# An mLSTM cell with experts: exponents of the decay matrix from two rounded products

### What does this kernel compute?

```python
ig, fg = gate_input @ ig_kernel + ig_bias, gate_input @ fg_kernel + fg_bias      # per head, of 4
cums = cumsum(log_sigmoid(fg))
log_D[s, t] = cums[s] - cums[t] + ig[t]        # t <= s, else -inf
max_log_D = max(log_D, axis=t)
D = exp(log_D - max_log_D)
C = (q @ k.T / sqrt(DH)) * D
normalizer = maximum(abs(C.sum(-1)), exp(-max_log_D))
h = C / (normalizer + 1e-6) @ v                # then normed per head, times a weight, added to x
...
xn = layernorm(layernorm(x)) * gamma + beta
abel_out = gelu(xn @ abel_w + abel_b)
w = softmax of the 2 largest of 8 logits
eo[e] = gelu(xn @ ew1[e] + eb1[e]) @ ew2[e] + eb2[e]        # hidden width 256
moe_out = sum_e w[e] * eo[e], then three products with expm(gens[i])
out = x + abel_out * (1 - gate) + moe_out * gate
```

### What does the change do?

The gate rows are split. ScalarE rounds the gate values (`avh`), GpSimd takes the rest (`avl` = `av` - `avh`) and scatters it to rows `ell` for each tile. `el`, `ell` and `er` are of the rounded type fp32r. The product `el` x `er` is then one of rounded operands, and a second one, `ell` x `er` over the 64 gate rows, adds the low part. `mx` is written rounded and read so everywhere (in `er` and in `mld`, from which exp(-max_log_D) comes). The lists of steps of all four engines are in another order; the number of warming products is the same (23).

```diff
-        mx = [sb(f"mx{i}", [P, S]) for i in range(len(NB))]
+        mx = [sb(f"mx{i}", [P, S], F32R) for i in range(len(NB))]
+        avh = [sb(f"avh{i}", [HALF, S], F32R) for i in range(len(NB))]
+        avl = [sb(f"avl{i}", [HALF, S]) for i in range(len(NB))]
         mld = [sb(f"mld{i}", [P, S]) for i in range(len(NB))]
-        el = sb("el", [P, TILES, 2, S])
-        er = [sb(f"er{i}", [P, NH, C, S]) for i in range(len(NB))]
+        el = sb("el", [P, TILES, 2, S], F32R)
+        ell = sb("ell", [HALF, TILES, 2, S], F32R)
+        er = [sb(f"er{i}", [P, NH, C, S], F32R) for i in range(len(NB))]
...
+            def gate_low(i):                                    # GpSimd
+
+                pool.wait_ge(s_avh, i + 1)
+                link.mark(("low", i), g.tensor_tensor(avl[i][:, :], av[i][0:HALF], avh[i][:, :].bitcast(F32), ALU.subtract))
+
+            def gate_rows_low(t):                               # GpSimd
+
+                i = batch_of(t)
+                link.need(("low", i))
+                pool.wait_ge(s_picks, i + 1)
+                g.tensor_tensor(ell[:, t], avl[i][:, :].unsqueeze(1).broadcast_to([HALF, 2, S]),
+                                beta[i][0:HALF, t - BATCHES[i][0], :].unsqueeze(2).broadcast_to([HALF, 2, S]), ALU.mult
+                                ).then_inc(s_ell, 1)
...
             empty_mask()                                        # GpSimd, order
-            empty_rows()
             empty_gates(0)
+            empty_gates(1)
...
+            fixed_delta(0)
+            gate_low(0)
+            gate_rows_low(0)
+            fixed_delta(1)
+            empty_rows()
+            gate_low(1)
+            gate_rows_low(1)
+            base_scale(0)
+            base_sum(0)
+            gate_rows_low(2)
+            gate_rows_low(3)
             weights_low(0)
             weights_low(1)
...
             norm_rstd(1)
             base_scale(1)
+            weights_low(5)
+            weights_low(6)
+            weights_low(7)
             base_sum(1)
...
+            def gate_high(i):                                   # ScalarE
+
+                act.wait_ge(s_av, i + 1)
+                a.activation(avh[i][:, :], av[i][0:HALF], ACT.Copy).then_inc(s_avh, 1)
...
-                v.tensor_tensor(mld[i][:, :], cum[i][:, :], mx[i][:, :], ALU.add).then_inc(s_mld, 1)
+                v.tensor_tensor(mld[i][:, :], cum[i][:, :], mx[i][:, :].bitcast(F32), ALU.add).then_inc(s_mld, 1)
...
                 m.matmul(bank, el[:, t].rearrange("r b s -> r (b s)"), er[i][:, :, :, :].rearrange("r h k s -> r k h s"),
+                         start=False, stop=False)
+                pe.wait_ge(s_ell, t + 1)
+                m.matmul(bank, ell[:, t].rearrange("r b s -> r (b s)"),
+                         er[i][0:HALF, :, :, :].rearrange("r h k s -> r k h s"),
                          start=False, stop=True).then_inc(s_e, 1)
...
             gates(0)                                            # TensorE, order
+            causal(0)
+            gates_t(0)
             warm_up(2)
             warm_up(2)
-            gates_t(0)
-            warm_up(1)
-            causal(0)
-            warm_up(1)
             each(exp_powers)
             scores(0)
+            exponents(0)
             least_normalizer(0)
-            exponents(0)
```

More of the change, by code:

```diff
@@ L576, in _ @@
             weights_low(4)
[L577 to L580, removed]
+            head_rstd(1)
             expert_shares(0)
             expert_weights(0)
-            head_rstd(1)
             normed_heads(1)
@@ L807, in _ @@
             softplus(0)
+            query_heads(0, 2)
+            query_heads(0, 3)
             query_log()
             query_rstd_later()
-            query_norm(1)
+            gate_high(0)
             gate_rows_of(0)
@@ L813, in _ @@
             exp_power(0)
+            query_norm(1)
+            decay(0)
+            least_normalizer(0)
             query_norm(2)
-            decay(0)
             query_norm(3)
-            least_normalizer(0)
             exp_power(1)
@@ L820, in _ @@
             transposed(2)
+            head_squares(0)
             exp_transposed(1)
+            head_log(0)
+            head_rstd(0)
+            transposed(3)
+            weights_high(0)
             query_heads(1, 0)
             query_heads(1, 1)
+            weights_high(1)
+            weights_high(2)
+            weights_high(3)
+            weights_high(4)
             query_heads(1, 2)
             query_heads(1, 3)
-            transposed(3)
-            head_squares(0)
-            weights_high(0)
@@ L847, in _ @@
-            square_turned(1, 1)
-            gate_rows_of(2)
+            query_heads(2, 0)
+            weights_high(5)
+            gate_size(1)
             norm_log(0)
             norm_rstd(0)
-            weights_high(6)
+            gate_exp(1)
+            softplus(1)
+            series_turned(1)
+            series_turned(0)
+            norm_t(0)
+            gate_high(1)
+            gate_rows_of(1)
+            square_turned(0, 1)
+            square_turned(0, 0)
+            query_heads(2, 1)
@@ L852, in _ @@
+            query_heads(2, 2)
+            square_turned(1, 1)
+            decay(1)
+            least_normalizer(1)
+            square_turned(1, 0)
+            gate_rows_of(2)
+            query_heads(2, 3)
             gate_rows_of(3)
+            norm_high(0)
             square_turned(2, 0)
             square_turned(2, 1)
[L855 to L859, removed]
-            square_turned(3, 1)
@@ L861, in _ @@
[L861 to L866, removed]
+            head_squares(1)
+            decay(2)
+            series_turned(2)
+            square_turned(3, 0)
+            square_turned(3, 1)
+            decay(3)
+            square_turned(4, 0)
             square_turned(4, 1)
-            square_turned(4, 0)
-            decay(2)
-            decay(3)
             gelu(0, 0, 0)
@@ L872, in _ @@
             gelu(0, 0, 1)
-            head_squares(1)
             route(0)
+            square_turned(0, 2)
             gelu(0, 1, 0)
             gelu(0, 1, 1)
-            weights_t(0)
-            square_turned(1, 2)
             gelu(0, 2, 0)
             gelu(0, 2, 1)
+            weights_t(0)
+            query_heads(3, 0)
+            query_heads(3, 1)
             gelu(0, 3, 0)
             gelu(0, 3, 1)
+            square_turned(1, 2)
             gelu_abel(0)
             gelu(0, 4, 0)
+            norm_t(1)
@@ L885, in _ @@
+            square_turned(2, 2)
+            weights_high(6)
             gelu(0, 4, 1)
+            weights_high(7)
             gelu(0, 5, 0)
[L887 to L890, removed]
             gelu(0, 5, 1)
             gelu(0, 6, 0)
-            query_heads(3, 1)
+            gelu(0, 6, 1)
+            norm_high(1)
+            gelu(0, 7, 0)
+            gelu(0, 7, 1)
+            head_squares(2)
+            square_turned(3, 2)
@@ L942, in _ @@
             norm_high(3)
+            norm_t(3)
             gelu(2, 7, 0)
@@ L1413, in _ @@
             query_stats(3)
+            query_moments(1)
             query_moments(3)
-            query_moments(1)
-            query_moments(2)
+            head_picks(1)
+            series_term(0, 1)
+            log_gates(0)
             query_variance(1)
-            log_gates(0)
-            query_shift()
+            chunk_picks(1)
             gate_sums(0)
@@ L1430, in _ @@
             series_term(1, 2)
-            series_term(2, 3)
[L1432 to L1439, removed]
+            series_term(0, 2)
+            negative_sums(0)
+            head_sums(0)
+            largest_sums(0)
+            centred_heads(0)
+            safe_sums(0)
+            series_term(2, 3)
             least_variance(0)
-            exp_join(1, 1)
@@ L1442, in _ @@
-            series_term(0, 3)
             square_sums(0)
             head_variance(0)
-            exp_join(1, 2)
+            series_term(0, 3)
+            series_term(1, 3)
+            head_scale(0)
+            normed_heads(0)
+            residual(0)
+            half_gate_bias()
+            norm_stats(0)
+            gate_bias(1)
+            exp_join(1, 1)
+            exp_join(1, 0)
+            norm_moments(0)
+            norm_variance(0)
             exp_join(0, 1)
             exp_join(0, 0)
-            head_scale(0)
@@ L1449, in _ @@
-            gate_bias(1)
-            exp_join(0, 2)
-            normed_heads(0)
+            norm_apply(0)
+            log_gates(1)
+            gate_sums(1)
+            gate_values(1)
             exp_square(0, 1)
-            residual(0)
+            gate_peaks(1)
             exp_square(0, 0)
[L1455 to L1462, removed]
@@ L1463, in _ @@
-            norm_variance(0)
-            decay_rows(1)
[L1465 to L1471, removed]
+            decay_rows(1)
             logits_out(0)
             first_peak(0)
+            exp_square(1, 1)
+            least_rows(1)
+            exp_square(1, 0)
```

(266 more changed lines are left out.)

156 lines of the change are left out of this document (57 added, 99 removed).

### What does the profiler show before the change?

How to read it: one execution, slowest core, us unless ns; L and a number is a source line. 1 busy time by engine, 2 the same in 40 slices (tenths; PEclk the granted TensorE clock), 3 DMA queues, 4 the chain that set the end, 5 groups by cost and what they waited for, 6 DMA issues and landing times.

```text
span 104.1 us, 2603 instructions; the slowest of 8 cores (103.5 to 104.1 us)
## 1 busy us (share of the span) xinstructions
PE 98.7 (95%) x817; PEld 89.7 (86%) x817; DVE 73.6 (71%) x310; ACT 64.7 (62%) x183; POOL 41.9 (40%) x90
## 2 busy tenths in 40 slices
PE   5999999997999999999999999999999999999970
PEld 6989878995564799999899899999999999999950
DVE  5777889999768636989794396885654297663682
ACT  4047899689899967378566517375747436574440
POOL 7662000220597067588534840069230205708000
PEclk9999999999999999999999999999999999999996
DMA  2769999820000000000000000000000000101012
GB/s 56 178 154 246 284 312 305 329 88 0 0 0 6 0 0 0 0 9 0 3 0 6 0 0 0 0 3 0 3 6 0 0 6 0 50 0 50 0 48 59
DMA packets 2477, 5.73 MB, mean 55 GB/s; under 512 B 352, under 2 KB 1440, under 8 KB 2208
## 3 DMA queue, kind: packets, MB, share of 16 engines
q1 hardware_dynamic: 2464, 5.57, 18.3%
HBM read 5.05 MB, written 0.52 MB: 54 GB/s over the span
## 4 chain that ended last, share of the span: by engine, by line
PE 87%; DVE 6%; DMA 2%; issue 1%; POOL 1%; DVEq 0%
PE pb L1844 28%; PE pb L1828 8%; PE pb L1830 7%; PE pb L1829 7%; PE pa L1688 4%; PE pb L1763 3%; PE pb L1677 2%; PE pa L1703 2%; DMA xs<-in_x 2%; PE pa L1805 2%; PE pb L1745 1%; PE pb L1642 1%; PE pa L1868 1%; PE pa L1866 1%; PE pa L1745 1%
## 5 line engine op out<-in xcount | busy, mean ns | idle before, releaser
L771 ACT ACTIVATE hT<-pb,prm 128x256 f32<-128x256 f32 x64 | 27.8, 471 | 22.8 <-PE pb L1830 13.4
L1844 PE MATMUL pb<-w2s,hT 128*128 128x128 f32 x252 | 32.7, 276 | 0.0
L1844 PEld LDWEIGHTS pb<-w2s,hT 128*128 128x128 f32 x252 | 30.3, 191 | 0.4 <-issue 0.2
L1335 DVE SCALAR_TENSOR_TENSOR acc<-pb,wr,acc 128x128 f32<-128x128 f32 x55 | 16.8, 345 | 8.0 <-PE pb L1844 7.7
L1828 PE MATMUL pb<-xnh,w1l 128*128 128x256 f32 x64 | 21.0, 328 | 0.0
L1830 PE MATMUL pb<-xnh,w1h 128*128 128x256 f32 x64 | 17.9, 279 | 0.0
L1829 PE MATMUL pb<-xnl,w1h 128*128 128x256 f32 x64 | 17.9, 279 | 0.0
L1828 PEld LDWEIGHTS pb<-xnh,w1l 128*128 128x128 f32 x64 | 12.1, 189 | 1.1 <-issue 0.6
L1829 PEld LDWEIGHTS pb<-xnl,w1h 128*128 128x128 f32 x64 | 12.2, 190 | 0.0
L1830 PEld LDWEIGHTS pb<-xnh,w1h 128*128 128x128 f32 x64 | 12.0, 188 | 0.0
L514 POOL TENSOR_TENSOR w1l<-w1f,w1h 128x256 fp32r<-128x256 f32 x8 | 5.6, 725 | 12.7 <-ACT w1h L722 12.7
(11 more groups left out here) (230 smaller groups left out, 207.2 us busy)
## 6 DMA issues: line engine op xcount, KB each, us to landing
w1f<-in_w SPq DMA_DIRECT2D x1, 1024.0 KB, 11.9
w2s<-in_w SPq DMA_DIRECT2D x1, 1024.0 KB, 15.9
vbd<-in_ctx_v SPq DMA_DIRECT2D x1, 792.0 KB, 15.1
xs<-in_x SPq DMA_DIRECT2D x1, 384.0 KB, 5.0
gmat<-in_gens SPq DMA_DIRECT2D x1, 384.0 KB, 6.6
cT<-in_ctx_t SPq DMA_DIRECT2D x1, 384.0 KB, 7.8
out<-res SPq DMA_DIRECT2D x3, 128.0 KB, 1.8
prm<-in_params SPq DMA_DIRECT2D x1, 287.0 KB, 12.1
```

What stands on the lines that cost most here:

```text
L771: a.activation(hT[:, e % 2, f, :], pb[:, f, 0:T], ACT.Gelu, bias=b1[:, HF * e + f:HF * e + f + 1]).then_inc(s_h, 1)
L1335: ins = v.scalar_tensor_tensor(out=acc[:, par, c, :], in0=product, scalar=weight, in1=acc[:, par, c, :], op0=ALU.mult, op1=ALU.add)
L1844: ins = m.matmul(output_bank(t, e, c), hT[:, e % 2, f, P * c:P * c + P], w2s[:, HF * e + f, :], start=(f == 0), stop=(f == HF - 1))
```

### How fast was the old version?

| | before |
|---|---|
| time, median of 3 runs | 106.27 us (105.87 to 106.44) |
| time of the profiled execution | 105.87 us |
| its span | 104.1 us (cores 103.5 to 104.1) |
| granted TensorE clock, cores | 0.991 to 1.0 |
| PE busy | 98.7 us, 95% |
| DVE busy | 73.6 us, 71% |
| ACT busy | 64.7 us, 62% |
| POOL busy | 41.9 us, 40% |
| share of the chain that ended last | PE 87%, DVE 6% |

### Did it help?

New time over old: 1.089, so slower.

| | before | after |
|---|---|---|
| time, median | 106.35 us (105.87 to 106.65, 4 runs) | 115.91 us (114.74 to 116.35, 4 runs) |
| ratio to before | | 1.089, 95% interval 1.084 to 1.094 |
| profiled execution: time, span | 105.87 us, 104.1 us | 114.74 us, 113.0 us (cores 111.0 to 113.0) |
| granted TensorE clock, cores | 0.991 to 1.0 | 0.935 to 0.982 |
| PE busy | 98.7 us, 95% | 102.6 us, 91% |

The account below looks back on a forecast made before the run. The prediction took TensorE to bound the kernel from 25.48 us on, VectorE before that. Its sum was 106.27 - 1.2 (tiles 1 to 3) - 0.1 (tile 0) = 104.97 us; it predicted 104.9 us, range 103.8 to 106.1.

Parts of the forecast that it names:

- GpSimd's new work costs nothing, because GpSimd idles and the low weights have slack: GpSimd between av (25.12 us) and er (26.47 us): idles 4.60 us, so about 2 us of new work costs nothing.
- two rounded products take 0.46 us a tile: Exponent product on TensorE: 0.46 us for 0.86, saving 0.40 us a tile; 1.2 us for tiles 1 to 3, 0.1 for tile 0.
- waits opened by the new order: Ahead of the first expert product or in VectorE's stretch: 2 us of waits, 107.0 us; chance of slower 0.11.
- the low part comes in time for tile 1: Between av (25.12 us) and er (26.47 us): low part needs about 1.2 us of 1.35 us; tile 0's gap about 1.3 us.
- TensorE bounds the stretch behind it: From 25.48 us on the chain of waits runs through TensorE, with next to no idle time where the change acts.

### Why was the prediction wrong?

The prediction was 104.9 us, from a sum of 104.97 us and so a gain of 1.3 us; the measured time is 115.91 us. Two steps failed.

**The step that cost the time: GpSimd's new work costs nothing, because GpSimd idles and the low weights have slack.** The main cause of the slowdown is here. GpSimd's unbroken run of SBUF reads (base rows, low rows of tiles 2 and 3, five low weights, 28.48 to 33.48 us) held back two tiny VectorE instructions, the router keys of tile 0, which read two operands in SBUF: 4.37 us in place of 0.4 us. The score product of tile 1 stood behind them in VectorE's list, so TensorE idled 3.6 us ahead of the values of tile 1, and then ran at half clock, for 10 us on the slowest core and for about 3.5 on the quickest. Four VectorE steps moved behind the score product, with nothing else touched, brought the time to 108.95 us; the low weights made in GpSimd's earlier idle stretch brought it to 109.73 us. So 6 to 7 us of the 9.6 us hang on this one hold. GpSimd's slack was judged by who waits for GpSimd's results. The cost came another way: from who is held up while GpSimd is at work.

The Trainium skill, page "SBUF — State Buffer", section "Who interferes with whom", says that a VectorE instruction with two SBUF inputs contends with a GpSimd instruction that reads SBUF, and one with at most one such input, outside the two-port modes, doesn't. The traces agree: the keys (two SBUF inputs) took 4.37 us beside GpSimd's run, and the score product (one in PSUM, one in SBUF) its plain 0.69 us beside the same run. The page has the port held for one whole instruction; here one key was held 4.23 us, over a chain of GpSimd instructions of some 0.4 to 0.7 us each, and the measurement decides.

**The half clock** was not in the prediction at all. With the wait filled by 14 warming products, whose result nobody reads, the hold stayed at 4.39 us, the clock stayed at 1.00 and the time was 111.97 us in place of 115.91 us. So 3.9 us were the clock, and 3.0 us (111.97 less 108.95, the kernel with the four VectorE steps moved) were the wait. The Trainium skill, page "TensorE: Matmul & The Clock Gate", section "What's actually happening", says that it is activity that releases TensorE from a half clock of 1.2 GHz, and that idling brings it back; the trace agrees, with 1.00 until 34 us and 0.50 behind 3.6 us of idling.

**The step that would have brought the gain: two rounded products take 0.46 us a tile.** It was scaled from the expert products, which start 0.115 us apart for 256 columns. Measured are 0.40 and 0.43 us for 512 columns, 0.83 us in all, against 0.86 us for the plain product. So the saving is 0.03 us a tile and not 0.40 us. The two products alone, in the old order of all lists, took 107.12 us against 106.28 us: 0.6% slower. With the keys set free there as well it was 107.30 us against 106.17 us. Even without the hold the forecast gain was not there: from tile 1's exponents to the first expert product TensorE took 7.85 us in place of 8.00 us, and more was lost ahead of that. Why these products go at half the rate of the expert products is open: reading the columns in one piece, two halves of 256 columns, and operands moved by 32 bytes all left it as it was.

**The rival that the prediction named, waits opened by the new order, was right in kind and far too small in size.** It put 2 us on it and 107.0 us. It named TensorE's wait for the low weights, which did not occur, and waits in the stretch ahead of 25.5 us that VectorE ends: there the changed kernel lost 0.8 us (tile 1's exponents start at 27.52 us against 26.72 us). The wait that cost the most, for the score product behind the held keys, it did not name. And order and split can't be priced apart: the new order alone took 109.25 us (+3.0 us), the products alone +0.8 us, both +9.6 us. The other 5.8 us come from their meeting: the split gives GpSimd four more instructions in this stretch, one for the low part and three for the low rows, 1.8 us of work. The first of them waits for ScalarE's rounded gate values until 26.51 us, and in the new order the base rows and all five low weights stand behind it, so the run ends at 33.48 us, 3.5 us later than with the new order alone. The new order also brings the keys 1.3 us forward (29.28 us against 30.55 us), and so the run covers them.

**Right were** that the low part comes in time for tile 1 (no wait ahead of either of its products) and that TensorE bounds the stretch behind it. In tile 0, where the same was said, TensorE waited 0.3 us for the low part on one core of the changed kernel and on six with the two products alone.

**What the new order costs by itself** is seen in part. With it alone seven cores have spans of 104.8 to 105.9 us, against 103.5 to 104.1 us in the kernel before: 1.3 to 1.8 us. The eighth, which sets the time, has 107.6 us and ran at 0.50 from 22 to 28 us; in each of the other executions the slowest core has a lowered mean clock too, and 106.9 to 107.5 us. Why the clock fell there was not found: from 17 to 22 us this core's TensorE shows no wait.

### What carries over to other kernels?

An idle engine isn't free when its work holds up another: before work goes to GpSimd, look at which VectorE instructions with two SBUF operands will run beside it, and what stands behind them. Suspect a hold where a small instruction has a mean far over its median (the keys here: 507 ns against 222 ns), since the profile counts it as busy and puts the idle time behind it down to "issue". Before a saving is forecast from a cheaper kind of operand, measure that instruction by itself, as the rate of a like one elsewhere in the kernel may not carry over.

### What did the hardware show that was not expected?

- The length of the hold varies. The key was held 4.23 us in the changed kernel and let in sooner in others: in the run with er laid out in one piece the longest key was 0.94 us, inside a GpSimd run of 3.47 us. The running maximum's scan took 0.82 us in place of 0.29 us under a run of 3.91 us (new order alone, core 4). What lets VectorE in between two GpSimd instructions was not found. On core 0 of the same kernel copies out of PSUM kept their 0.28 us beside such a run, where the sum `mld`, with both inputs in SBUF, took 0.62 us in place of 0.21 us.
- Products of rounded operands didn't all go at one rate: the expert products take 0.115 us for 256 columns, the exponents' rounded products, written as halves, 0.20 to 0.22 us for 256.
- A wait of 3.6 us cost as much again by the clock that it took away: 3.9 us of the slowest core's time, 3.0 us of the median core's.
